# A paged-attention decoder block in fp32: cached keys laid out turned in DRAM, pages gathered through a DRAM ring

### What is the reference?

```python
kc = k_cache[block_table].reshape(bsz, L, HK, D)      # 16 pages of 32 keys: L = 512, HK = 8, D = 128
vc = v_cache[block_table].reshape(bsz, L, HK, D)
k_all = jnp.concatenate([kc, k], axis=1)
v_all = jnp.concatenate([vc, v], axis=1)
...
scores = jnp.einsum('bqhd,bkhd->bhqk', q, k_all) * SCALE      # 4 query heads for each of the 8 key heads
scores = jnp.where(valid[:, None, None, :], scores, -1e+30)
probs = jax.nn.softmax(scores, axis=-1)
o = jnp.einsum('bhqk,bkhd->bqhd', probs, v_all)
```

### Which lines change?

The host stores the cached keys of each page and head turned (128 x 32 in place of 32 x 128), apart from the values. In the kernel, each of the 16 pages of a step is copied from the cache to a ring of four slots in DRAM, three steps ahead; two steps ahead, one transfer loads the step's keys (128 partitions, 16 runs of 32 floats each) and one its values. The transposes of cached keys are gone, and `kH` and `kL` read `k_raw` in SBUF. Before the first load stand the copies of three steps.

```diff
+RING = 4
-        kv_raw = [sbuf(f"kv_raw{i}", [P, KT, 2, P]) for i in range(2)]
+        k_raw = [sbuf(f"k_raw{i}", [P, CACHE]) for i in range(2)]
+        v_raw = [sbuf(f"v_raw{i}", [P, KT, P]) for i in range(2)]
+        gathered = nc.dram_tensor("gathered", [RING, 2, NPAGE * PAGE * P], FP32).ap()
...
-            def load_pages(m, p):
+            def copy_pages(m, slot):
...
-                wait(sp, cache_turned, m - 1)
+                for j in range(NPAGE):
+                    sp.dma_start(gathered[slot, :, j * PAGE * P:(j + 1) * PAGE * P].rearrange("a (r e) -> r a e", r=16),
+                                 heads_of_pages[bass.ds(numbers[j] * G + g, 1), :, :].rearrange(
+                                     "o a (r e) -> r (o a) e", r=16)).then_inc(pages_copied[slot], 16)
+
+            def load_pages(m, p, slot, times):
+
+                wait(sp, cache_lo, m - 1)
                 wait(sp, v_lo, m - 1)
-                for j in range(NPAGE):
-                    rows = slice(PAGE * (j % 4), PAGE * (j % 4 + 1))
-                    sp.dma_start(kv_raw[p][rows, j // 4, :, :],
-                                 heads_of_pages[bass.ds(numbers[j] * G + g, 1), :, :].rearrange(
-                                     "o s (a d) -> (o s) a d", a=2)).then_inc(kv_in[p], 16)
+                sp.wait_ge(pages_copied[slot], 16 * NPAGE * times)
+                sp.dma_start(k_raw[p][:, :].rearrange("d (j s) -> d j s", j=NPAGE),
+                             gathered[slot, 0, :].rearrange("(j d s) -> d j s", j=NPAGE, d=P)).then_inc(kv_in[p], 16)
+                sp.dma_start(v_raw[p][:, :, :],
+                             gathered[slot, 1, :].rearrange("(t k d) -> k t d", t=KT, k=P)).then_inc(kv_in[p], 16)
...
-            def turn(n, p):
-                load_pages(n + 2, p)
+            def turn(i, r):
+                n = i * RING + r
+                copy_pages(n + 3, (r + 3) % RING)
+                load_pages(n + 2, r % 2, (r + 2) % RING, i + (r + 2) // RING + 1)
+                sp.wait_ge(kv_in[r % 2], 32 * (i * (RING // 2) + r // 2 + 1))
                 load_weights(n + LEAD + 1)
 
             load_weights(LEAD)
-            load_pages(0, 0)
-            load_pages(1, 1)
+            for m in range(3):
+                copy_pages(m, m)
+            load_pages(0, 0, 0, 1)
+            load_pages(1, 1, 1, 1)
             turn(0, 0)
...
@@ scalar
-                    act.wait_ge(cache_turned, m + 1)
+                    hold(act, act_passed, kv_in[q], 32 * (m // 2 + 1))
                     wait(act, scored, m * R)
-                    A.copy(kH[:, 0:CACHE], scores[0][:, 1, :]).then_inc(cache_hi, 1)
+                    A.copy(kH[:, 0:CACHE], k_raw[q][:, :]).then_inc(cache_hi, 1)
@@ vector
-                    rest(kL[:, 0:CACHE], scores[0][:, 1, :], kH[:, 0:CACHE]).then_inc(cache_lo, 1)
+                    rest(kL[:, 0:CACHE], k_raw[q][:, :], kH[:, 0:CACHE]).then_inc(cache_lo, 1)
@@ tensor
-                def turn_cached_keys():
-
-                    pe.wait_ge(kv_in[q], 16 * NPAGE * (m // 2 + 1))
+                def turn_new_keys():
+                    pe.wait_ge(k_ready, m + 1)
                     if works:
                         pe.wait_ge(exp_done, n * R + 3)
-                    for t in range(KT):
-                        last = nc.tensor.transpose(scores[0][:, 1, t * P:(t + 1) * P], kv_raw[q][:, t, 0, :],
-                                                   ident[:, :])
-                    last.then_inc(cache_turned, 1)
...
-                    turn_cached_keys()
                     turn_new_keys()
```

More of the change, by code:

```diff
@@ L135, in attention @@
         prob_turned, pv_done, out_done = sem("prob_turned"), sem("pv_done"), sem("out_done")
-        cache_turned, q_turned, k_turned = sem("cache_turned"), sem("q_turned"), sem("k_turned")
+        q_turned, k_turned = sem("q_turned"), sem("k_turned")
         late_ok, exp_done, pt_hi, kv_copied, k_sq, q_sq = (sem(x) for x in (
@@ L156, in attention @@
         kv_in = [sem("kv_in0"), sem("kv_in1")]
+        pages_copied = [sem(f"pages_copied{i}") for i in range(RING)]
         def hold(engine, passed, semaphore, value):
@@ L183, in _ @@
         def _(sp):
-            heads_of_pages = kv_cache.rearrange("n g s d -> (n g) s d")
-            def load_pages(m, p):
+            heads_of_pages = kv_cache.rearrange("n g a e -> (n g) a e")
+            def copy_pages(m, slot):
                 b, g = m % B, m // B
@@ L205, in load_weights @@
                              ).then_inc(w_in, 16)
-            def turn(n, p):
-                load_pages(n + 2, p)
+            def turn(i, r):
[3 more added lines that the diff above has]
+                sp.wait_ge(kv_in[r % 2], 32 * (i * (RING // 2) + r // 2 + 1))
                 load_weights(n + LEAD + 1)
             load_weights(LEAD)
-            load_pages(0, 0)
-            load_pages(1, 1)
+            for m in range(3):
+                copy_pages(m, m)
+            load_pages(0, 0, 0, 1)
+            load_pages(1, 1, 1, 1)
             turn(0, 0)
             sp.dma_start(w3[:, :, :], w3T).then_inc(w3_in, 16)
[L216 to L219, removed]
+            with sp.Fori(0, (STEPS - 4) // RING) as i:
+                for r in range(1, RING + 1):
+                    turn(i, r)
+            load_pages(STEPS - 1, 1, (STEPS - 1) % RING, STEPS // RING)
             for p in range(2):
-                sp.wait_ge(kv_in[p], 16 * NPAGE * STEPS // 2)
+                sp.wait_ge(kv_in[p], 32 * STEPS // 2)
         @block.gpsimd
@@ L248, in turn @@
                         hold(pool, pool_passed, pv_done, (n - 1) * JT)
-                    hold(pool, pool_passed, kv_in[p], 16 * NPAGE * (n // 2 + 1))
+                    hold(pool, pool_passed, kv_in[p], 32 * (n // 2 + 1))
                     rounded(vH[p][:, KT, :], kv[p][:, 1, :]).then_inc(v_hi, 1)
-                    rounded(vH[p][:, 0:KT, :], kv_raw[p][:, :, 1, :]).then_inc(v_hi, 1)
+                    rounded(vH[p][:, 0:KT, :], v_raw[p][:, :, :]).then_inc(v_hi, 1)
                     hold(pool, pool_passed, v_hi, (n + 1) * 2)
                     Gp.tensor_tensor(vL[p][:, KT, :], kv[p][:, 1, :], vH[p][:, KT, :].bitcast(FP32), ALU.subtract)
-                    Gp.tensor_tensor(vL[p][:, 0:KT, :], kv_raw[p][:, :, 1, :], vH[p][:, 0:KT, :].bitcast(FP32),
+                    Gp.tensor_tensor(vL[p][:, 0:KT, :], v_raw[p][:, :, :], vH[p][:, 0:KT, :].bitcast(FP32),
                                      ALU.subtract).then_inc(v_lo, 1)
@@ L564, in project_out @@
                         last.then_inc(out_done, 1)
-                def turn_cached_keys():
-                    pe.wait_ge(kv_in[q], 16 * NPAGE * (m // 2 + 1))
+                def turn_new_keys():
+                    pe.wait_ge(k_ready, m + 1)
                     if works:
                         pe.wait_ge(exp_done, n * R + 3)
-                    for t in range(KT):
-                        last = nc.tensor.transpose(scores[0][:, 1, t * P:(t + 1) * P], kv_raw[q][:, t, 0, :],
-                                                   ident[:, :])
-                    last.then_inc(cache_turned, 1)
-                def turn_new_keys():
-                    pe.wait_ge(k_ready, m + 1)
                     nc.tensor.transpose(scores[0][:, 0, 0:P], k_rot[:, :], ident[:, :]).then_inc(k_turned, 1)
@@ L1404 @@
         "wkn": given["L2_cond_k_norm_w"],
-        "kv_cache": _np.concatenate([given["L2_cond_k_cache"], given["L2_cond_v_cache"]], axis=3).transpose(0, 2, 1, 3),
+        "kv_cache": _np.stack([given["L2_cond_k_cache"].transpose(0, 2, 3, 1).reshape(PAGES, G, PAGE * P),
+                               given["L2_cond_v_cache"].transpose(0, 2, 1, 3).reshape(PAGES, G, PAGE * P)], axis=2),
         "w3T": columns(given["L3_cond_W"]),
```

### What did one profiled run look like?

The page is one execution under the profiler, slowest core; times in us unless marked ns, Lnnn a source line. Parts: engine busy times, 40 slices in busy tenths (PEclk is TensorE's granted clock), DMA queues, the critical chain, the costliest instruction groups (busy, mean ns, idle before and its releaser), DMA issues. The chain is left out here.

```text
span 1334.6 us, 31389 instructions
## 1 busy us (share of the span) xinstructions
PE 1248.3 (94%) x7248; PEld 1084.9 (81%) x7248; DVE 976.0 (73%) x2203; ACT 790.7 (59%) x1625; POOL 895.3 (67%) x1289
## 2 busy tenths in 40 slices
PE   2199789999999999999999999999999999999978
PEld 0178678888888888888888888888888888888857
DVE  7557367777777777777777777777777777777633
ACT  3133366666666666666666666666666666666544
POOL 5785277777777777777777777777777777777511
PEclk9999799999999999999999999999999999999989
DMA  4030122111111111111111111111111111111035
GB/s 171 21 104 19 42 83 53 51 51 51 47 45 49 49 49 49 49 49 49 51 51 51 51 51 43 48 49 49 49 49 49 49 50 51 51 51 42 0 127 197
DMA packets 69303, 76.46 MB, mean 57 GB/s; under 512 B 19489, under 2 KB 52514, under 8 KB 68898
## 3 DMA queue, kind: packets, MB, share of 16 engines
q1 hardware_dynamic: 69282, 76.22, 19.6%
HBM read 74.05 MB, written 2.10 MB: 57 GB/s over the span
## 5 line engine op out<-in xcount | busy, mean ns | idle before, releaser
L323 ACT ACTIVATE prob<-scores,bias,q_inv 128x640 f32<-128x640 f32 x256 | 226.6, 885 | 302.9 <-DVE bias L420 302.9
L392 DVE TENSOR_TENSOR ptL<-turned,ptH 128x512 fp32r<-128x512 f32 x320 | 220.9, 691 | 128.7 <-ACT ptH L316 128.7
L414 DVE CUSTOM_DVE_ANT_0 scores<-scores,late 128x640 f32<-128x640 f32 x256 | 211.5, 826 | 37.3 <-PE scores L59 37.3
L240 POOL TENSOR_SCALAR prob<-prob,den_inv 128x640 f32<-128x640 f32 x256 | 205.5, 803 | 19.7 <-DVE den_inv L425 19.7
L316 ACT CAST ptH<-turned 128x512 fp32r<-128x512 f32 x320 | 179.9, 584 | 62.3 <-PE turned L520 57.7
L520 PE MATMUL turned<-ident,prob 128*128 128x128 f32 x1280 | 193.0, 274 | 0.1
L520 PEld LDWEIGHTS turned<-ident,prob 128*128 128x128 f32 x1280 | 160.9, 141 | 27.4 <-POOL prob L240 0.4
L59 PE MATMUL p_q<-wH,xH 128*128 (+1 forms) x512 | 178.6, 349 | 2.8 <-DVE xL L392 2.3
L59 PE MATMUL p_q<-wH,xL 128*128 (+1 forms) x512 | 173.5, 339 | 0.0
L59 PE MATMUL p_q<-wL,xH 128*128 (+1 forms) x512 | 173.3, 338 | 0.0
L59 PE MATMUL scores<-kH,qH 128*128 128x320 f32 x512 | 165.2, 323 | 2.7 <-ACT prob L323 1.7
(11 more groups left out here) (216 smaller groups left out, 3045.0 us busy)
## 6 DMA issues: line engine op xcount, KB each, us to landing
kv_raw<-in_kv_cache SPq DMA_DIRECT2D x1024, 32.0 KB, 1.6
wr<-in_wall SPq DMA_DIRECT2D x71, 320.0 KB, 2.9
raw_mask<-in_mask SPq DMA_DIRECT2D x8, 1024.0 KB, 5.5
acc<-in_x SPq DMA_DIRECT2D x1, 2048.0 KB, 10.5
xTs<-in_xT SPq DMA_DIRECT2D x1, 2048.0 KB, 14.9
out<-y SPq DMA_DIRECT2D x8, 256.0 KB, 2.2
W<-in_w SPq DMA_DIRECT2D x1, 1024.0 KB, 5.5
w<-in_w1T SPq DMA_DIRECT2D x1, 1024.0 KB, 5.0
```

Source lines behind the costliest of these rows:

```text
L240: done = Gp.tensor_scalar(prob[p][:, h, :], prob[p][:, h, :], den_inv[p][:, h:h + 1], 1.0, ALU.mult, ALU.mult)
L323: A.activation(prob[p][:, h, :].rearrange("p (a k) -> p a k", a=2), scores[h % 2][:, :, 0:HALF], ACT.Exp, bias=bias[p][:, h:h + 1], scale= ...
L392: return V.tensor_tensor(o, full, high.bitcast(FP32), ALU.subtract)
L414: V.tensor_tensor_reduce(out=s, in0=s, in1=late[p][:, :, :], scale=1.0, scalar=LOWEST, op0=ALU.subtract, op1=ALU.max, accum_out=row_max[:, ...
```

### How long did it take before?

| | before |
|---|---|
| runs, median (lowest to highest) | 1330.04 us (1327.73 to 1333.85) |
| profiled execution, span | 1334.6 us |
| PE busy | 1248.3 us (94%) |
| DVE busy | 976.0 us (73%) |
| ACT busy | 790.7 us (59%) |
| POOL busy | 895.3 us (67%) |
| mean granted TensorE clock | 0.988 |
| packets of the DMA queue q1 | 69282, 76.22 MB, 19.6% of 16 engines' span |
| transfers `kv_raw`<-`in_kv_cache` | 1024 of 32.0 KB, 1.6 us from issue to landing |

### What did the forecast say?

Steady turns were taken as bound by TensorE, the start of attention by the first keys' transfers. The sum was 1330 + 24 (start) - 9 (turns) = 1345 us, range 1330 to 1362 us.

### Faster or slower?

New time over old: 1.0242, so slower.

| | before | after |
|---|---|---|
| median of 4 runs (lowest to highest) | 1329.57 us (1327.73 to 1333.85) | 1362.88 us (1362.13 to 1366.69) |
| profiled execution, span | 1334.6 us | 1360.3 us |
| PE busy | 1248.3 us (94%) | 1232.7 us (91%) |
| mean granted TensorE clock | 0.988 | 0.978 |
| queue q1: packets, MB, share of 16 engines | 69282, 76.22, 19.6% | 235170, 109.78, 31.4% |

The ratio of after to before is 1.0242 (95% interval 1.0218 to 1.0265): slower, by 33.3 us of the medians.

The account below looks back on a forecast made before the run.

Parts of the forecast that it names:

- Both terms of the sum: Start of attention: 24 us more, once; steady turns: about 0.15 us less each over some 62 turns, 9 us.
- the start costs 24 us: Start of attention: 48 copies before the first load bring the first keys near 182 us in place of 158 us.
- TensorE will wait for the queries from GpSimd: Steady turns: queries pass VectorE and GpSimd until 607.93 us, so about 0.15 of 0.44 us a turn returns, 9 us.
- the forecast's limit: Steady turns: the queries' chain through VectorE and GpSimd does not shrink and holds TensorE, leaving about 0.15 us a turn.
- the queue and the transfers stay hidden in the turns: Steady turns: SyncE queue, waiting 6.1 us a turn, carries two added issues; transfers of some 10 us stay hidden.
- The strongest way to the other side: Queries' chain does not hold TensorE: 27 us back, start loses only 18 us, 1321 us; faster by over 0.5% given 0.09.

### Why was the prediction wrong?

Forecast were 1345 us, within 1330 to 1362 us; measured were 1362.88 us. The direction was right and so was the place of the loss, the start of attention. Both terms of the sum were off, and on the same side: the start was to cost 24 us and measured 31.4, the turns were to give back 9 us and gave 0.6.

**The main cause of the loss is the wait for the first keys.** The change puts the copies of three steps, 48 of 0.81 us each, before the first load. From the start of the attention stage to the first read of cached keys by ScalarE pass 45.5 us in place of 14.1, and from there to the end 1174.9 us in place of 1175.8. With the first two steps loaded straight from the input and all others through the ring, the kernel took 1331.4 us against 1330.76 us of the kernel before, a ratio of 1.0008 (0.9997 to 1.0019).

**Step: the start costs 24 us. Mis-sized; it measured 31.4 us.** The forecast priced a copy from DRAM to DRAM by the page load from DRAM to SBUF, 28.24 us for 48; they took 38.75 us, 10.5 us more. The load behind them was guessed to land 7 us after its issue, from a mean of 60 ns a packet; from issue to the first read of keys passed 185.45 - 180.57 = 4.9 us, and the mean packet of the changed kernel took 0.314 x 16 x 1360.3 / 235170 = 29 ns, since most are now short. So the two errors partly cancelled: 24 + 10.5 - 2.1 = 32.4 us, less 1.2 us because the forecast counted from the first transpose before (157.66 us) and not from ScalarE's read of the keys (158.82 us), is close to the 31.4 us measured. With each copy written to one contiguous place, in 16 packets of 2 KB in place of 32 of 1 KB, it still took 0.75 us of the queue, so its shape explains a quarter of the extra price. The copies follow each other one every 0.81 us while each lands 2.1 us after its issue, and from 150 to 180 us the DMA engines are busy for 0.14 of the time: issue sets the pace, not the data. In the Trainium skill, "Perfetto Trace Analysis", section on the HWDGE DMA instruction, the reported time of such an instruction runs from its semaphores' release until its descriptors are generated and the issuing engine is free for the next; the rows agree, with 0.55 us in a copy's instruction against 2.1 us to its landing.

**Step: TensorE will wait for the queries from GpSimd, so that 0.15 of 0.44 us a turn come back, 9 us in all. This step failed.** TensorE waits earlier in its order, for `ptL`, the low part of the split of part 3 of the turned probabilities, made by VectorE, 0.40 us in every turn. The forecast looked at what stands behind the removed transposes but skipped the nearest consumer, the product with values. Before, its operand was ready 0.06 us ahead of it, because the transposes had filled the time. The turn went from 17.333 to 17.324 us. With the transposes alone taken out of the kernel before and its page loads kept, it took 1330.16 us against 1331.52 us, and TensorE waited the same 0.40 us a turn for `ptL`. With that low part made for a quarter of its columns in the changed kernel, the turn fell by 0.163 us and the time to 1354.48 us, and the wait for the queries appeared, 19.4 / 52 = 0.37 us a turn: the forecast's limit exists, as the second one in line.

**Step: the queue and the transfers stay hidden in the turns. Right, but narrowly.** The queue waited 6.1 us a turn before and 0.45 us after, since 16 copies take 12.8 us of it in place of 8.8 us and two loads come on top. With another microsecond a turn the queue would need some 0.5 us more than a turn lasts (an estimate from these rows). Just after the start it does not stay hidden: with the first two steps loaded directly, 32 copies stand in front of a load of weights, ScalarE waits 0.99 and 0.51 us for weights, and the turns from the second to the sixth read of keys take 2.0 us more than in the kernel before without its transposes.

**The strongest way to the other side** wanted all 0.44 us a turn back. The kernel before without its transposes would then have taken some 27 us less; it took 1.4 us less.

What stays open: the traces differ by 30.4 us from the stage's start to the end, the medians by 33.3 us. The stage starts near 140 us in some executions and near 144 us in others, for different kernels alike. The three profiled executions of experiments that started late took 2.4 to 4.5 us more than the median of their kernel, while those that started early took from 2.8 us less to 0.2 us more; the trace of the kernel before started late and that of the changed one early, and the medians hold an unknown mix. Why a copy between two places in DRAM costs the queue more than a page load was narrowed only by a quarter. With the first two steps loaded directly, the stretch from the first scores to the end took 3.1 us more than before (1176.9 and 1173.8 us); 2.0 us of it lie in the turns just after the start, and the rest was not traced.

### What carries over to other kernels?

Work taken from a saturated engine is worth something only if no operand behind it comes late: go through its next consumers in program order, nearest first, and write down when each operand is ready; the first one without slack is the new limit. A prefetch that runs further ahead pays its depth before the first use; count the issues that now stand in front of the first load, and price them by transfers of the same kind on both ends. A queue that hides its work in the steady state can still set the start.

### What did the runs show of the hardware?

- A transfer of 32 KB from DRAM to DRAM in 32 runs of 1 KB took 0.81 us of the SyncE queue (0.55 us of it in the instruction itself), or 0.75 us (0.49 us) with one regular stride and 16 packets of 2 KB, against 0.59 us (0.32 us) for 32 KB from DRAM to 32 partitions.
- Three transfers of 512 KB from DRAM to DRAM whose outermost dimension was 2 ran at 49 to 57 GB/s and 0.12 to 0.13 of the DMA engines' time, and a load issued behind them spent 18.91 us in its instruction, against 1.1 us in the steady turns.
- A load of 256 KB in 2048 runs of 128 bytes landed 3.6 us after its issue (median of 64), against 3.9 us for 256 KB in 512 runs of 512 bytes, issued just after it.
- A stall of 35 us left TensorE at a granted clock of 0.50, its lower level, for the windows from 160 to 190 us, and at 0.93 and 0.66 in the next two windows of 10 us; yet from the first keys to the end the kernel took no longer than before (1174.9 and 1175.8 us). Before the change that stretch began at a lowered clock, too, 0.68 from 160 to 170 and 0.83 from 170 to 180 us.
